# Graph kernel: the last four groups of sweep three are added and normed from on-chip tiles, and groups are summed six batches sooner

## Chip, core and metric

The kernel runs on one core of one Trainium2 chip. The metric is the time of one execution on the device in microseconds (us), as the median of three runs.

## The reference

Two graph layers on 50,000 nodes with 64 features and 50,000 edges, sorted by destination. The first layer sends normed features along weighted edges three times and averages; the second is attention over each source's edges, followed by a GRU cell.

```python
h = relu(layernorm(x))                       # [50000, 64]
out = h / 4
for _ in range(3):                           # the three sweeps
    h = segment_sum(h[src] * w[:, None], dst, N)
    out = out + h / 4
x = x + out
h2 = relu(layernorm(x))                      # the second norm
feat = [h2[src], edge_attr, h2[dst]]         # attention over the edges of a source
e = exp(score(feat) - segment_max(...)); msg = segment_sum(alpha * lin(h2[dst]), src)
result = x + where(deg > 0, gru(h2, msg), h2)
```

## The kernel before, in words

The kernel is written with raw engine queues and semaphores: each engine has its own block of code, and what stands first in a queue is done first. Nodes and edges are padded to 392 tiles of 128 rows each. Eight tiles are a group, so there are 49 groups, numbered 0 to 48.

**A sweep** (three in all) takes 112 batches of seven steps. For each batch VectorE builds seven one-hot matrices (`hots`, L1398), and TensorE multiplies them with gathered rows into PSUM (L898 opens the batch, L900 is the 14 passes, L902 closes it). GpSimd gathers the rows of the edges' sources, eight gathers of 128 rows for each group (L519); after the eight gathers of one group it waits for the landing of the group before and signals it (L574; L576 for the last). `hots` of batch b waits until TensorE is done with batch b-4. When a group of nodes is complete in PSUM, ScalarE scales it into one of four tiles `Y[m]`, m = g % 4 (`empty`, L674), and stores that tile to memory as `t_y[k+1]` (L677).

**The end of sweep three.** `bigt` holds x plus the first sweeps' sums of all nodes (added by `partial`, between batches 10 and 58). To this the result of sweep three must be added. SyncE loads group g of `t_y[3]` into one of two tiles `XR` (`y4_load`, L456, whose address is two groups behind: it waits until group g-2 has been added). `second_norm(g)` on VectorE waits for that load, adds (L1426) and takes the statistics of the eight tiles (L1430). When the last group of a chunk is in, 19 short instructions (L1157 to L1444) compute the chunk's scale and shift and write them beside the rows. The chunks are bounded by `LN2 = (0, 13, 26, 39, NC)`, with NC = 49: three chunks of 13 groups and one of 10. SyncE stores each finished chunk of 66-wide rows to `t_xr` (`rows_store`, L461). VectorE sums group g after the hots of batch (399 + 8g) // 7 + 9 of sweep three at the earliest, groups 0 to 40 in this way, the others after the last hots.

**After sweep three**, five queues begin the exchange stage. ScalarE computes relu of each group into `H2` (L699; two tiles, so group g waits for the store of group g-2 and for its sum with x). VectorE adds x to it (`default_rows`, L1469). SyncE stores both (L495 to `t_h2`, L497 to `out`), then loads rows of `t_h2` back (L505 once, L484 for each batch) with the relative indices (L473). TensorE turns node rows into edge rows by 112 batches of products with one-hots (L948), ScalarE copies them out and stores them to `t_dst` (L716, L720), one store waiting for the one before. At the same time GpSimd gathers 392 tiles from `t_xr`, which it may begin only when all chunks of rows have been stored. Its queue then waits for the last store to `t_dst`, and the attention stage begins: 56 batches in which GpSimd gathers (L519) and scatters (L523).

## Time and profile before

| what | us |
|---|---|
| median of three runs | 3479.58 (3478.7 to 3489.2) |
| profiled execution, its own time | 3482.05 |
| its span, first to last instruction | 3480.3 |
| sweep three | about 1310 to 1851 |
| from the end of sweep three to the first exchange batch | 1851 to 1883 |
| exchange stage | 1883 to 2411 |
| attention stage | 2411 to 3480 |

All times inside the profile are counted from the start of its span. A row of the timeline has its start, its length, engine and line, operation, tiles and how many instructions were merged (x7); in brackets stands how long the engine was idle ahead of it and what released it. A row of the chain has its start, its length and what the end of the program hung on in that time. The letters q (SPq, ACTq) mark the issuing of a transfer and not its run.

### The profile page before, as it was taken

To read this page: it belongs to the slowest core of one execution; us is meant where nothing else is said; L and a number is where in the kernel's file an instruction comes from. 1 tells how busy PE (TensorE), PEld (TensorE's weight loads), DVE (VectorE), ACT (ScalarE), POOL (GpSimd) and SP (SyncE) were. 2 spreads that over 40 slices of the span, in tenths; PEclk is the share of its full clock that TensorE was granted. 3 is DMA by queue.
4 is the path that set the end of the run, shared out by engine and by line. 5 is a ranking of instruction groups with operands and counts; after the bars stand their busy time and mean duration, and the time that the engine had idled before them with its cause. 6 is when DMAs were issued, how large, how long until landed. Compare 5 with 4: busy or idle time off the path is not lost.

```text
span 3480.3 us, 54513 instructions
## 1 busy us (share of the span) xinstructions
PE 2326.3 (67%) x11346; PEld 2069.5 (59%) x11347; DVE 2131.5 (61%) x6979; ACT 1192.2 (34%) x4176; POOL 2347.2 (67%) x2372
## 2 busy tenths in 40 slices
PE   3224777776787876677774667886767666666664
PEld 1214777775777775666673556775655555555553
DVE  6997555554555545998784222111777777777776
ACT  7860111111111111111114663112555554555553
POOL 0006777776777766777773777776677777777775
PEclk7555555555555555555555555555887788778777
DMA  7029222221222223774448999886111111111110
GB/s 158 1 76 146 53 50 53 50 53 43 50 53 50 54 56 95 211 211 136 140 143 237 260 260 228 205 211 141 22 25 24 23 24 25 24 24 25 25 23 16
DMA packets 457319, 322.25 MB, mean 93 GB/s; under 512 B 320145, under 2 KB 354446, under 8 KB 457138
## 3 DMA queue, kind: packets, MB, share of 16 engines
q1 hardware_dynamic: 243122, 176.17, 19.0%
q0 software_dynamic: 75328, 76.20, 12.1%
q10 hardware_dynamic: 138688, 68.17, 6.8%
q14 instruction: 154, 1.26, 0.1%
q8 instruction: 27, 0.44, 0.1%
HBM read 191.73 MB, written 136.45 MB: 94 GB/s over the span
## 4 chain that ended last, share of the span: by engine, by line
POOL 38%; issue 21%; DMA 19%; PE 6%; DVE 3%; SPq 2%; ACT 1%; POOLq 1%; ACTq 0%; DVEq 0%
POOL space L519 29%; POOL out_dram L523 9%; DMA space<-t_y,srct_i 7%; DMA space<-t_h 6%; PE psum L900 4%; DMA t_dst<-work 3%; DMA t_dst<-space 3%; PE psum L948 1%; DMA space<-t_dst,lst 1%; SPq L482 1%; DVE scr L1562 1%; SPq L480 1%; PE psum L995 0%; ACT space L782 0%; DVE scr L1553 0%
## 5 line engine op out<-in xcount | busy, mean ns | idle before, releaser
L519 POOL DMA_INDIRECT space<-t_y,srct_i x1176 | 1158.4, 985 | 604.6 <-issue 327.4
L900 PE MATMUL psum<-space 128*128 x4704 | 1089.9, 424 | 0.1
L900 PEld LDWEIGHTS psum<-space 128*128 128x128 f32 x4704 | 1028.8, 330 | 15.6 <-issue 0.2
L1398 DVE TENSOR_SCALAR space<-iota_n,drel,space 128x128 f32<-128x128 f32 x2352 | 643.9, 361 | 527.5 <-PE psum L902 519.0
L674 ACT ACTIVATE space<-psum,space 128x64 f32<-128x64 f32 x1176 | 257.4, 330 | 1360.4 <-PE psum L902 1360.3
L523 POOL DMA_INDIRECT out_dram<-scr,lst x392 | 417.3, 1064 | 139.1 <-issue 118.3
L519 POOL DMA_INDIRECT big<-t_xr,lst x392 | 387.1, 988 | 177.2 <-issue 133.2
L519 POOL DMA_INDIRECT space<-t_dst,lst x392 | 377.1, 962 | 119.5 <-issue 116.1
L948 PE MATMUL psum<-space 128*128 x1568 | 363.3, 425 | 0.0
L948 PEld LDWEIGHTS psum<-space 128*128 128x128 f32 x1568 | 342.8, 330 | 4.9
L976 PE MATMUL psum<-rhs,work 128*128 128x144 f32 x784 | 244.6, 409 | 150.9 <-ACT work L761 150.9
L898 PE MATMUL psum<-zeros_b 128*128 128x64 bf16 x336 | 78.1, 233 | 392.4 <-POOLq L574 224.3
L898 PEld LDWEIGHTS psum<-zeros_b 128*128 128x128 bf16 x336 | 35.2, 105 | 461.5 <-issue 461.5
L976 PEld LDWEIGHTS psum<-rhs,work 128*128 128x128 f32 x784 | 194.0, 294 | 164.7 <-issue 138.2
L995 PE MATMUL psum<-rhs_n,space 128*128 128x320 f32 x784 | 232.0, 446 | 38.5 <-DVE space L1576 19.3
L1576 DVE TENSOR_TENSOR space<-psum,bias_n 128x320 f32<-128x320 f32 x392 | 190.7, 491 | 69.2 <-PE psum L995 54.3
L977 PE MATMUL psum<-rhs_e,work 113*128 113x144 f32 x784 | 228.6, 387 | 0.0
L1480 DVE TENSOR_SCALAR space<-space,node_of 128x896 f32<-128x896 bf16 x112 | 80.1, 715 | 241.2 <-DMA space<-t_rel 240.8
L995 PEld LDWEIGHTS psum<-rhs_n,space 128*128 128x128 f32 x784 | 145.0, 192 | 110.1 <-ACT space L740 32.6
L977 PEld LDWEIGHTS psum<-rhs_e,work 113*128 113x128 f32 x784 | 191.5, 288 | 0.0
L964 PE MATMUL psum<-ident,space 128*128 128x128 f32 x392 | 69.1, 329 | 161.4 <-DMA space<-t_dst,lst 161.4
L964 PEld LDWEIGHTS psum<-ident,space 128*128 128x128 f32 x392 | 52.8, 166 | 188.1 <-issue 176.1
(383 smaller groups left out, 2943.7 us busy)
## 6 DMA issues: line engine op xcount, KB each, us to landing
t_y<-space ACTq DMA_DIRECT2D x147, 256.0 KB, 2.4
space<-t_h SPq DMA_DIRECT2D x113, 256.0 KB, 3.2
work<-t_y SPq DMA_DIRECT2D x98, 256.0 KB
space<-t_rel SPq DMA_DIRECT2D x112, 224.0 KB, 3.9
space<-t_y,srct_i POOLq DMA_INDIRECT x1176, 2.5
t_dst<-space ACTq DMA_DIRECT2D x57, 256.0 KB
t_dst<-work ACTq DMA_DIRECT2D x56, 256.0 KB, 4.0
t_y<-space SPq DMA_DIRECT2D x49, 256.0 KB, 2.1
```

What stands on the lines that cost most here:

```text
L519: pool.indirect_dma_start(out=dst_ap, out_offset=None, in_=table, in_offset=bass.IndirectOffsetOnAxis(ap=idx, axis=0)).then_inc(s, 16)
L523: pool.indirect_dma_start(out=table, out_offset=bass.IndirectOffsetOnAxis(ap=idx, axis=0), in_=src_ap, in_offset=None, bounds_check=bound, ...
L674: S.activation(Y[m][:, i * D:(i + 1) * D], acc[:, (GC * m + i) * D:(GC * m + i + 1) * D], ACT.Copy, scale=scale[:, bass.ds(c, 1)]).then_in ...
L898: T.matmul(acc[:, bass.ds(off[2 * B], D)], zeros_b, zeros_b[:, 0:D], start=True, stop=False)
L900: T.matmul(acc[:, bass.ds(off[B + i], D)], hotf[m][:, i * P:(i + 1) * P], ring_w[:, bass.ds(off[i], D)], start=False, stop=False)
L948: T.matmul(acc[:, bass.ds(off[i], D)], hotf[m][:, i * P:(i + 1) * P], ring_h[:, bass.ds(off[B + i], D)], start=False, stop=False)
L964: mm = T.transpose(psT[i // 4][:, (i % 4) * P:(i % 4 + 1) * P], G4[k][:, i * WG:i * WG + P], ident[:, :])
L976: T.matmul(o, ftS[h][:, i * P:(i + 1) * P], rhs1[:, :], start=True, stop=False)
L977: T.matmul(o, eaT[h][:, :], rhs_e[:, i * H1:(i + 1) * H1], start=False, stop=True).then_inc(at_h, 1)
L995: T.matmul(banks[i % 3][:, 0:5 * D], ftG[k % 2][:, i * P:(i + 1) * P], rhs_n[:, :], start=True, stop=True).then_inc(gr_m, 1)
L1398: v.tensor_scalar(hotf[m][:, i * P:(i + 1) * P], iota_n[:, :], drel[:, c:c + 1], wst[:, c:c + 1], ALU.is_equal, ALU.mult).then_inc(s.hot, 1)
L1576: v.tensor_tensor(gates[k % 2][:, i, :], banks[i % 3][:, 0:5 * D], bias_n[:, :], ALU.add).then_inc(gr_p, 1)
```

## The change

Five things are altered. `LN2` gets one more bound, so the last chunk of 10 groups becomes one of 6 (39 to 44) and one of 4 (45 to 48). In sweep three ScalarE no longer stores groups 45 to 48; they stay in `Y[1]`, `Y[2]`, `Y[3]` and `Y[0]`, and VectorE adds them from there, waiting for ScalarE's count alone. SyncE loads only groups 0 to 44 and stores the chunk of six right behind the last load. In sweep three the sum of group g may come after the hots of batch (399 + 8g) // 7 + 3 instead of + 9, for groups 0 to 44. And the last sum, with its norm, now stands ahead of the first two `default_rows`, which it followed before. ScalarE's loop is twelve turns shortened to eleven with the twelfth written out.

```diff
-LN2 = (0, 13, 26, 39, NC)
+LN2 = (0, 13, 26, 39, NC - 4, NC)
...
-            for g in range(NC):
+            for g in range(NC - 4):
                 y4_load(g)
                 if g - 2 in LN2[1:]:
                     rows_store(LN2.index(g - 2) - 1)
+            rows_store(len(LN2) - 3)
...
+                    if k == 2 and stays:
+                        return
                     act.wait_ge(s.out, GC * g + 5 * GC)
                     act.dma_start(grouped(t_y[k + 1], g), by_group(Y[m])).then_inc(s.s[m], 16)
...
-                dve.wait_ge(n_ld[m], 16 * (g // 2 + 1))
                 rows_g = bigt[:, g * GC:(g + 1) * GC, 0:D]
-                v.tensor_tensor(rows_g, rows_g, XR[m].rearrange("p (t f) -> p t f", f=D), ALU.add).then_inc(n_x, 1)
+                if g < NC - 4:
+                    dve.wait_ge(n_ld[m], 16 * (g // 2 + 1))
+                    y4 = XR[m]
+                else:
+                    dve.wait_ge(SW[2].out, GC * (g + 1) + 4 * GC)
+                    y4 = Y[g % 4]
+                v.tensor_tensor(rows_g, rows_g, y4.rearrange("p (t f) -> p t f", f=D), ALU.add).then_inc(n_x, 1)
...
-                while b >= 2 * NQ + 59 and normed[0] < NC and 2 * NQ + (NT + 7 + GC * normed[0]) // B + 9 <= b:
+                while b >= 2 * NQ + 59 and normed[0] < NC and 2 * NQ + (NT + 7 + GC * normed[0]) // B + 3 <= b and normed[0] < NC - 4:
                     second_norm(normed[0])
-            for g in range(normed[0], NC - 1):
+            for g in range(normed[0], NC):
                 second_norm(g)
...
-            for g in range(2):
-                default_rows(g)
-            second_norm(NC - 1)
-            for g in range(2, NC):
+            for g in range(NC):
                 default_rows(g)
```

On SyncE's queue, from the store of the third chunk of rows on, there stood before (t_xr is the table of normed rows, space<-t_y a load of sweep three's result, t_h the table `t_h2`):

```order
L461 DMA t_xr<-big 128x13x528
L456 DMA space<-t_y 128x512 x7
L495 DMA t_h<-work 128x512
L497 DMA out_dram<-work 128x8x64
L495 DMA t_h<-work 128x512
L497 DMA out_dram<-work 128x8x64
L461 DMA t_xr<-big 128x10x528
L495 DMA t_h<-work 128x512
L497 DMA out_dram<-work 128x8x64
L495 DMA t_h<-work 128x512
L497 DMA out_dram<-work 128x8x64
L505 DMA space<-t_h 128x512
```

The same stretch of SyncE's queue in the changed kernel (whose lines are numbered one higher from here on):

```order
L456 DMA space<-t_y 128x512 x3
L461 DMA t_xr<-big 128x6x528
L496 DMA t_h<-work 128x512
L498 DMA out_dram<-work 128x8x64
L496 DMA t_h<-work 128x512
L498 DMA out_dram<-work 128x8x64
L461 DMA t_xr<-big 128x4x528
L496 DMA t_h<-work 128x512
L498 DMA out_dram<-work 128x8x64
L496 DMA t_h<-work 128x512
L498 DMA out_dram<-work 128x8x64
L506 DMA space<-t_h 128x512
```

Four loads are gone, and the store of ten groups has become one of six ahead of the exchange stage and one of four at the old place.

On VectorE, around the hots of the last two batches of sweep three, there stood before (space<-iota_n,drel are the hots, big<-big,space a sum, tl<-big the statistics):

```order
L1444 SCALAR_TENSOR_TENSOR big<-tl 128x104
L1398 TENSOR_SCALAR space<-iota_n,drel,space 128x128 x7
L1426 TENSOR_TENSOR big<-big,space 128x8x64
L1430 BN_STATS tl<-big 128x6 x8
L1398 TENSOR_SCALAR space<-iota_n,drel,space 128x128 x7
L1426 TENSOR_TENSOR big<-big,space 128x8x64
L1430 BN_STATS tl<-big 128x6 x8
L1426 TENSOR_TENSOR big<-big,space 128x8x64
```

At the same place in the changed kernel (L1406 is the hots, L1439 the sum, L1457 the last instruction of a norm):

```order
L1406 TENSOR_SCALAR space<-iota_n,drel,space 128x128 x7
L1439 TENSOR_TENSOR big<-big,space 128x8x64
L1443 BN_STATS tl<-big 128x6 x8
L1165 TENSOR_TENSOR tl<-tl 128x48
...
L1457 SCALAR_TENSOR_TENSOR big<-tl 128x48
L1406 TENSOR_SCALAR space<-iota_n,drel,space 128x128 x7
L1439 TENSOR_TENSOR big<-big,space 128x8x64
```

The norm of 104 columns (the third chunk) that stood two batches before the end has moved to seven batches earlier, and a norm of 48 columns stands between the last two batches.

At the end of VectorE's sums there stood before (L1469 is `default_rows`):

```order
L1430 BN_STATS tl<-big 128x6 x8
L1469 TENSOR_TENSOR work<-big,work 128x512 x2
L1426 TENSOR_TENSOR big<-big,space 128x8x64
L1430 BN_STATS tl<-big 128x6 x8
L1157 TENSOR_TENSOR tl<-tl 128x80
```

And in the changed kernel (L1482 is `default_rows`):

```order
L1439 TENSOR_TENSOR big<-big,space 128x8x64
L1443 BN_STATS tl<-big 128x6 x8
L1165 TENSOR_TENSOR tl<-tl 128x32
...
L1457 SCALAR_TENSOR_TENSOR big<-tl 128x32
L1482 TENSOR_TENSOR work<-big,work 128x512 x5
```

The last norm is 32 columns wide instead of 80, and the first two sums with x now follow it.

## Rows read from the trace of the kernel before

**Rows 1.** The page: the chain that ended last, by engine.

```profile
POOL 38%; issue 21%; DMA 19%; PE 6%; DVE 3%; SPq 2%; ACT 1%; POOLq 1%; ACTq 0%; DVEq 0%
```

**Rows 2.** Busy time by stage: stretch, length, engines, granted clock, DMA share, GB/s.

```profile
1883.00:2411.00 528.00, 385.87 (x1793) 357.72 (x1793) 107.42 (x155) 184.89 (x457) 381.33 (x386) 0.50 0.92 229
2411.00:3480.00 1069.00, 690.09 (x3202) 574.71 (x3202) 761.24 (x2781) 539.95 (x1684) 796.29 (x786) 0.78 0.12 23
```

**Rows 3.** The chain in order of time, 1795 to 1885 us.

```profile
1830.74 6.10 DMA space<-t_y,srct_i
...
1874.29 4.43 DMA space<-t_h
```

**Rows 4.** The timeline of TensorE at the end of sweep three and after it.

```profile
1814.59 0.23 PE L898 MATMUL psum<-zeros_b 128*128 128x64 bf16 x1
...
1837.10 0.23 PE L898 MATMUL psum<-zeros_b 128*128 128x64 bf16 x1 [5.20 <-POOLq L576]
...
1843.55 0.23 PE L898 MATMUL psum<-zeros_b 128*128 128x64 bf16 x1 [3.00 <-issue]
...
1850.38 0.24 PE L911 MATMUL psum<-zeros_b 128*128 128x64 bf16 x1
...
1883.32 0.23 PE L946 MATMUL psum<-zeros_b 128*128 128x64 bf16 x1 [4.30 <-DMA space<-t_h]
```

**Rows 5.** The timeline of SyncE's issues, 1760 to 1910 us.

```profile
1831.10 0.45 SPq L461 DMA_DIRECT2D t_xr<-big  x1
1834.24 20.54 SPq L456 DMA_DIRECT2D space<-t_y  x7
...
1866.13 0.38 SPq L461 DMA_DIRECT2D t_xr<-big  x1
```

**Rows 6.** Transfers by issue, 1780 to 1870 us: size, median us to landing.

```profile
t_xr<-big SPq DMA_DIRECT2D x1, 3432.0 KB, 12.3
```

**Rows 7.** The timeline of VectorE, 1780 to 1905 us.

```profile
1791.56 1.88 DVE L1398 TENSOR_SCALAR space<-iota_n,drel,space 128x128 f32<-128x128 f32 x7
...
1821.77 0.34 DVE L1157 TENSOR_TENSOR tl<-tl 128x104 f32<-128x104 f32 x1
...
1827.62 0.35 DVE L1444 SCALAR_TENSOR_TENSOR big<-tl 128x104 f32<-128x104 f32 x1
...
1844.00 0.69 DVE L1426 TENSOR_TENSOR big<-big,space 128x512 f32<-128x512 f32 x1 [6.95 <-DMA space<-t_y]
1844.73 1.11 DVE L1430 BATCH_NORM_STATS2 tl<-big 128x6 f32<-128x64 f32 x8
...
1860.70 0.30 DVE L1157 TENSOR_TENSOR tl<-tl 128x80 f32<-128x80 f32 x1
...
1865.73 0.31 DVE L1444 SCALAR_TENSOR_TENSOR big<-tl 128x80 f32<-128x80 f32 x1
```

**Rows 8.** The timeline of ScalarE, 1820 to 1910 us.

```profile
1850.60 1.75 ACT L674 ACTIVATE space<-psum,space 128x64 f32<-128x64 f32 x8 [8.15 <-PE psum L902]
...
1852.79 10.81 ACT L699 ACTIVATE work<-big 128x64 f32<-128x64 f32 x32 [0.43 <-ACT space L674]
1875.35 5.41 ACT L699 ACTIVATE work<-big 128x64 f32<-128x64 f32 x16 [11.74 <-DMA t_h<-work]
```

**Rows 9.** The timeline of GpSimd, 1780 to 1910 us.

```profile
1810.35 0.95 POOL L519 DMA_INDIRECT space<-t_y,srct_i  x1 [0.30 <-issue]
...
1875.38 0.95 POOL L519 DMA_INDIRECT big<-t_xr,lst  x1 [43.70 <-DMA t_xr<-big]
```

**Rows 10.** The timeline of GpSimd where the exchange stage ends.

```profile
2411.73 0.94 POOL L519 DMA_INDIRECT space<-t_xr,fix_idx  x1 [15.72 <-DMA t_dst<-space]
```

**Rows 11.** The chain in order of time, 1760 to 1785 us, at the second chunk's store.

```profile
1768.75 7.37 DMA space<-t_y,srct_i
```

**Rows 12.** The end of sweep two: GpSimd's last gather, TensorE's last instruction.

```profile
1293.98 0.94 POOL L519 DMA_INDIRECT space<-t_y,srct_i  x1 [0.30 <-issue]
...
1308.42 0.24 PE L911 MATMUL psum<-zeros_b 128*128 128x64 bf16 x1
```

More of the change, by code:

```diff
@@ L662, in _, with empty @@
                 scale = dinv2 if k < 2 else dlast
-                def empty(g, m, w, u):
+                def empty(g, m, w, u, stays):
                     act.wait_ge(s.done, w & 127)
@@ L681, in _, with four @@
                 act.sem_inc(s.out, 4 * GC)
-                with act.Fori(0, 12) as t:
+                def four(t, stays):
                     _, ws = nc.values_load_multi_w_load_instructions(done_t[0:1, bass.ds(4 * t, 4)], engines=(ACTE,),
@@ L685, in _ @@
                     for m in range(4):
-                        empty(4 * t + m, m, ws[m], t)
+                        empty(4 * t + m, m, ws[m], t, stays and m > 0)
+                with act.Fori(0, 11) as t:
+                    four(t, False)
+                four(11, True)
                 _, ws = nc.values_load_multi_w_load_instructions(done_t[0:1, 48:49], engines=(ACTE,), min_val=1, max_val=NQ, skip_runtime_bounds_check_because=COUNTED)
-                empty(48, 0, ws[0], 12)
+                empty(48, 0, ws[0], 12, True)
             def relu(g):
```

## The prediction, made before the changed kernel was run

> **What bounds the kernel now.** I first read the chain that ended last by engine [rows 1]: GpSimd leads, so GpSimd's gathers and scatters pace most of the time. I then cut the span at the stage bounds [rows 2] and read the one place that the change touches, the handover from sweep three to the exchange stage, queue by queue.
>
> In sweep three GpSimd gathers without a gap, one gather each 0.95 + 0.30 = 1.25 us [rows 9], so 10 us for a group; TensorE needs a batch each 3.42 us (the last two batches ran from 1843.55 to 1850.38 [rows 4]), and a group is 112/49 = 2.29 batches, some 8 us. So TensorE waits for gathers, and can make up a delay of some 2 us for each group.
>
> At the end of the sweep this is what happened. VectorE finished the norm of the third chunk at 1827.97, and SyncE issued its 3432 KB store at 1831.10 [rows 5, 7]. That was 0.36 us behind the last gather, which started at 1830.74 and took 6.10 us to land [rows 3]. TensorE began batch 109 at 1837.10, released by GpSimd's last signal, and then stood for 3.00 us ahead of batch 110 for no reason that the profile shows [rows 4]. It closed the sweep at 1850.62. In sweep two no such store runs: from the start of the last gather, 1293.98, to TensorE's last instruction, 1308.42 + 0.24, there were 14.7 us [rows 12], against 19.9 in sweep three (1830.74 to 1850.62).
>
> After the sweep (call its end E = 1850.6) ScalarE empties group 48 and runs four groups of relu without a gap, 10.81 us or 2.70 each [rows 8]. VectorE must sum group 48 and do a norm of 80 columns, done at 1866.04 [rows 7], so SyncE stores the last ten groups of rows at 1866.13 [rows 5]. All that SyncE issues after it goes through the same queue: ScalarE waited 11.74 us, till 1875.35, for the store of `H2` to land [rows 8], and the load that opens the exchange went out at 1874.29 and took 4.43 us [rows 3]. The first exchange batch ran at 1883.32 [rows 4], E + 32.7. GpSimd began its 392 gathers at 1875.38 [rows 9], E + 24.8, after 43.70 us of waiting. The exchange stage then takes 528 us and the attention stage 1069 us [rows 2]; GpSimd is ready 15.72 us ahead of the last store to `t_dst` [rows 10]. So the store chain, not GpSimd, ends the exchange stage, and what the first exchange batch gains, the end gains, as long as GpSimd's start does not fall back by more than 15.7 us against it.
>
> **The change, part by part.**
>
> *Sums six batches sooner.* This moves work, and removes none. The hots of batch 103 start at 1791.56 [rows 7]. Group 38 and the norm of 104 columns (1821.77 to 1827.97, 6.2 us) now follow these, so VectorE is 6.2 us late from about 1802. Its hots are some three batches, 10 us, ahead of TensorE, so that is covered; without the cover it would cost the 6.2. SyncE's store of the third chunk follows its load of group 41, which waits for the sum of group 39, so it goes out at about 1805 instead of 1831. It needs 12.3 us [rows 6] and so lies on the gathers of group 46, the last of which starts at 1810.35 [rows 9]. The second chunk's store shows what that does: a gather beside it took 7.37 us to land [rows 11]. So group 46 lands by about 1817.8 and batch 105, which started at 1814.59 [rows 4], starts 3.2 us late. From there 4 batches of 3.5 us bring batch 109 to 1831.8, and that batch waits for the last gather anyway. Price 0, with 2 to 3 us of cover left.
>
> *Group loads behind that store.* The load of group 42 was issued at 1834.24 behind the store and its sum ran at 1844.00, with VectorE idle for 6.95 us [rows 5, 7]. The same now happens near batch 108: that store runs until about 1818, the sum is due at about 1816, so VectorE waits some 2 us, inside its lead. Price 0.
>
> *Last gather.* It starts at 1830.74 in both. The chunk of six groups is normed after the hots of batch 110, which wait for batch 106 (1814.6 or 1817.8 and two batches of 3.5: 1822 to 1825); with hots, sum and norm, 1.9 + 1.8 + 4.5, that is 1830 to 1833, so its 1584 KB store (264 KB a group) goes out within some 2 us of the last gather, as it did before (0.36). With no collision the sweep ends at 1830.74 + 14.7 = 1845.4, a gain of 5.2; with the full one it ends as before, gain 0. Issued 0 to 2 us behind the last gather and half as long, it is nearer to the clean case, and I take 0.8 us of extra landing and 0.5 of the 3.00 us stall. **Gain 3.9, ends 0 and 5.2.** The hots of batch 111 are then built by about 1835 and needed at about 1842: the added norm ahead of them costs nothing, and would cost all beyond these 7 us.
>
> *Group 48 on chip, norm of its own.* From E: ScalarE's eight copies end at E + 1.8 [rows 8]; the sum and its statistics take 0.69 + 1.11 [rows 7], E + 3.7. The norm took 6.2 us at 104 columns and 5.3 at 80 [rows 7]. Carried on in a line this is 3.6 at 32 columns; were it all fixed cost, 5.3. I take 4.2, for the instructions are short and mostly fixed: E + 7.9. The Trainium skill, "VectorE: DVE Perf Modes", section "The TRN2 errata — SBUF-src ops pay a fixed extra latency per instruction", says that each short VectorE instruction carries a fixed part whatever its width, which speaks against splitting a norm; by its fitted (N + 151) cycles at 0.96 GHz, 19 instructions of 32 columns are an estimated 3.6 us. That would bring the first exchange batch 0.6 us sooner than the sum here has it.
>
> The first two `default_rows` now follow this norm: E + 8.6 and E + 9.4. ScalarE's third group of relu waits for the first, so ScalarE stands from E + 7.3 to E + 8.7, then 2.7 to E + 11.5. The store of the second `H2` tile is issued only after the first output store, at E + 9.2; before, landings were quick enough that relu ran on without a gap [rows 8], so it lands by E + 12. Relu of the fourth group ends at E + 14.8, its store and output store follow, and the opening load goes out at E + 16.2 instead of E + 23.7. From there to the first batch there were 9.0 us (1874.29 to 1883.32); with 4.43 of it a landing in a queue that had a 2640 KB store in it, I take 7.9. So the first batch is at **E + 24.1 instead of E + 32.7, gain 8.6**. Ends: 10.4 if landings and norm are at their best, 3.3 if the norm costs 5.3, the second `H2` store lands behind the row store (4 us more) and the opening still needs 9.0.
>
> *GpSimd's start.* The store of four groups is 1056 KB, at 12.3 us for 3432 KB about 3.8 us; issued at E + 10, landed at E + 14 or 15, against E + 24.8. It gains as much as the batches or more, so the reserve of 15.7 us stays. Four stores and four loads of 256 KB vanish beside the path. Exchange and attention run the same instructions: 0, with 2 us of scatter for two long stages.
>
> Sum: 3.9 + 8.6 = 12.5. The profiled execution, 3482.05, becomes 3469.55. The median shown, 3479.58, lies 2.47 below the profiled one, so the forecast is 3479.58 - 12.5 = **3467.1**.
>
> **The rivals.**
>
> *The sweep does not end sooner.* The new store of six groups strikes the last gather, or the third chunk's store keeps TensorE late past 1834. What decides is whether group 46 lands after about 1820, and whether the store goes out before 1832. For: a norm always ends near the hots, and [rows 3] shows what a 0.36 us distance costs. Then only 8.6 are left: 3471.0. Chance 0.22. The Trainium skill, "DMA: Bandwidth & Descriptors", section "Queues, rings and completion order", says that each DMA engine takes turns between the queues that have work. By that rule a store on another queue slows a gather whatever the store's length, which speaks for this rival; by it the last gather would again need about 6 us once the store has begun.
>
> *The handshake eats the gain.* The order sum, norm, output, relu, store, load is now one chain, where before two `default_rows` ran ahead. With the lower end of 3.3 and 3.9 of the sweep: 3472.4; with neither, 3476.3. Against it: the wait of 11.74 us behind the long store [rows 8] is far more than what the chain adds. Chance 0.11.
>
> *Slower.* The third chunk's store now lies on two groups that are still being gathered, and GpSimd signals a group only in order. Were its gathers to wait for the whole store and more, GpSimd itself, which has about one group of eight dispatched ahead, would stop: after 1821.6. A stop of GpSimd moves all of the sweep. To pass the gain of 8.6 it must last over 8.6 us, so group 46 must land after about 1830, 20 us after its gather; the longest landing beside such a store was 7.37 [rows 11]. If it happened with 16 us of stop, the time would be 3479.6 + 16 - 8.6 = 3487. Chance 0.07, with room for longer late stages.
>
> *No effect.* If the exchange stage, whose DMA share is 0.92 [rows 2], were set by bytes and by GpSimd's gathers and not by its first batch, an earlier start would be given back: 3479. Against it: the bytes are the same and all start sooner. Counted within the two above.
>
> **How the numbers follow.** Forecast as worked out 0.60, the sweep's end unchanged 0.22, handshake 0.11, slower 0.07. The three runs shown spread over 10.5 us, so about 0.3%, 10.4 us, is what a measurement can tell from no change. The forecast lies 2.1 us beyond it, and the two partial cases inside it. Some of the forecast's own width falls short of 0.3% and some of the first rival's beyond: faster 0.60, same 0.33, slower 0.07. The forecast's bounds are 3479.6 - 17.6 = 3462.0 and 3476.3; with the scatter of the late stages I give 3459.5 to 3477.5.
>
> **What would show it.** Third row store near 1805; last gather still at 1830.7 and landed in 3 to 4 us; no 3 us stall ahead of batch 110; last matmul of the sweep at 1845 to 1847; a norm of 32 columns of about 4 us; ScalarE's wait of 11.74 us gone; opening load at E + 16; GpSimd's first `t_xr` gather at E + 15; first exchange batch near 1871; stages of 528 and 1069 us as before. A GpSimd gap in sweep three, or a longer exchange stage, would prove me wrong.

## The result and the profile after

| kernel | median us | ratio to the kernel before, with its 95% interval |
|---|---|---|
| before, in the same series | 3488.57 (20 runs) | 1 |
| changed | 3473.99 (20 runs) | 0.9973 [0.9962, 0.9984] |
| changed, second series | 12 runs | 0.9979 [0.9966, 0.9992] |
| changed, third series | 11 runs | 0.9983 [0.9974, 0.9992] |

The changed kernel is faster by 9.4, 7.3 and 5.9 us (one less the ratio, times 3488), each good to 3 to 5 us. The two medians of the first series lie further apart, by 14.6 us; its ratio says 9.4, and the two later series (medians 6.2 and 8.0 us apart) agree with that, so I go by the ratios. The forecast was 12.5 us, beyond the 0.3% that was named as the bound; each of the three comes out inside it. The first interval still holds the forecast's 12.5; the other two, which end at 11.9 and 9.1 us, do not. The median of 3473.99 lies in the forecast's range. The profiled execution spans 3467.0 us. Its sweep three began 4.57 us later than before, since sweeps one and two scatter by some us; so times are best counted from sweep three's first gather (1313.34 before, 1317.91 after) or from E, the sweep's end.

SyncE's queue of the changed kernel (start, length, line, operation), to set against [rows 5]:

```profile
1806.83 0.43 SPq L461 DMA_DIRECT2D t_xr<-big  x1
1809.97 17.13 SPq L456 DMA_DIRECT2D space<-t_y  x3
1839.84 0.38 SPq L461 DMA_DIRECT2D t_xr<-big  x1
...
1862.54 0.70 SPq L461 DMA_DIRECT2D t_xr<-big  x1
...
1868.02 0.72 SPq L506 DMA_DIRECT2D space<-t_h  x1
```

The third chunk's store went out at 1806.83 instead of 1831.10, and the opening load at 1868.02 instead of 1874.29.

TensorE at the end of sweep three and the start of the exchange, to set against [rows 4]:

```profile
1814.45 0.23 PE L906 MATMUL psum<-zeros_b 128*128 128x64 bf16 x1 [4.03 <-issue]
...
1820.71 0.23 PE L906 MATMUL psum<-zeros_b 128*128 128x64 bf16 x1 [2.82 <-DVE space L1406]
...
1839.12 0.23 PE L906 MATMUL psum<-zeros_b 128*128 128x64 bf16 x1 [0.34 <-POOLq L577]
...
1845.08 0.23 PE L906 MATMUL psum<-zeros_b 128*128 128x64 bf16 x1 [2.52 <-ACT space L675]
...
1851.91 0.24 PE L919 MATMUL psum<-zeros_b 128*128 128x64 bf16 x1
1871.38 0.21 PE L915 MATMUL psum<-zeros_b 128*128 128x64 bf16 x1 [19.22 <-DMA space<-t_h]
1875.15 0.23 PE L954 MATMUL psum<-zeros_b 128*128 128x64 bf16 x1 [3.56 <-DMA space<-t_h]
```

The rows at 1814.45 and 1820.71 open batches 103 and 104, those at 1839.12 and 1845.08 batches 109 and 110. The first exchange batch is the row at 1875.15. E = 1852.15. The stall ahead of batch 110 is still there, with 2.52 us in place of 3.00.

The chain that ended last, at the last gather and at the opening of the exchange, to set against [rows 3]:

```profile
1835.33 3.52 DMA space<-t_y,srct_i
...
1868.02 3.27 DMA space<-t_h
```

The last gather landed clean, in 3.52 us where it had taken 6.10.

VectorE from the norm of group 48 (`[6.92 <-ACT` is the idle time ahead of the sum), to set against [rows 7]:

```profile
1853.92 0.69 DVE L1439 TENSOR_TENSOR big<-big,space 128x512 f32<-128x512 f32 x1 [6.92 <-ACT space L675]
1854.65 1.11 DVE L1443 BATCH_NORM_STATS2 tl<-big 128x6 f32<-128x64 f32 x8
1855.79 0.21 DVE L1165 TENSOR_TENSOR tl<-tl 128x32 f32<-128x32 f32 x1
...
1859.90 0.22 DVE L1457 SCALAR_TENSOR_TENSOR big<-tl 128x32 f32<-128x32 f32 x1
1860.27 1.30 DVE L1482 TENSOR_TENSOR work<-big,work 128x512 f32<-128x512 f32 x2
```

The norm of 32 columns took 1855.79 to 1860.12, 4.3 us. ScalarE, to set against [rows 8]:

```profile
1853.73 5.42 ACT L707 ACTIVATE work<-big 128x64 f32<-128x64 f32 x16
1861.08 2.76 ACT L707 ACTIVATE work<-big 128x64 f32<-128x64 f32 x8 [1.93 <-DVE work L1482]
1864.09 2.76 ACT L707 ACTIVATE work<-big 128x64 f32<-128x64 f32 x8 [0.25 <-issue]
```

The wait of 11.74 us is gone; the new one, for the first output sum, is 1.93 us. GpSimd's first gather from `t_xr` and the end of the exchange stage, to set against [rows 9, 10]:

```profile
1868.47 0.94 POOL L520 DMA_INDIRECT big<-t_xr,lst  x1 [32.14 <-DMA t_xr<-big]
...
2398.24 0.94 POOL L520 DMA_INDIRECT space<-t_xr,fix_idx  x1 [7.44 <-DMA t_dst<-space]
```

### The profile page after: what moved, and what is told of

Read it like the earlier page. It is cut to its first block, busy times and chain, and to the rows that moved or that the text cites. A ratio compares the mean times of both kernels' runs of the same rounds, so it can differ in the third digit from the quotient of the medians.

```text
span 3467.0 us, 54378 instructions
## 1 busy us (share of the span) xinstructions
PE 2327.6 (67%) x11346; PEld 2071.0 (60%) x11347; DVE 2129.2 (61%) x6998; ACT 1191.7 (34%) x4176; POOL 2353.3 (68%) x2372
## 4 chain that ended last, share of the span: by engine, by line
POOL 39%; issue 20%; DMA 17%; PE 9%; DVE 4%; SPq 1%; ACT 1%; POOLq 1%; ACTq 0%; DVEq 0%
POOL space L520 28%; POOL out_dram L524 11%; DMA space<-t_y,srct_i 6%; DMA space<-t_h 5%; PE psum L908 4%; PE psum L956 2%; DMA t_dst<-space 2%; DMA t_dst<-work 2%; DVE space L1406 1%; SPq L483 1%; SPq L481 1%; PE psum L1003 0%; PE psum L906 0%; DVE big L1420 0%; DVE big L1419 0%
## 5 line engine op out<-in xcount | busy, mean ns | idle before, releaser
L1406 DVE TENSOR_SCALAR space<-iota_n,drel,space 128x128 f32<-128x128 f32 x2352 | 642.1, 359 | 525.1 <-PE psum L910 516.7
L520 POOL DMA_INDIRECT space<-t_dst,lst x392 | 381.4, 973 | 119.5 <-issue 119.5
```

Of the source, the lines that this page charges most:

```text
L520: pool.indirect_dma_start(out=dst_ap, out_offset=None, in_=table, in_offset=bass.IndirectOffsetOnAxis(ap=idx, axis=0)).then_inc(s, 16)
L1406: v.tensor_scalar(hotf[m][:, i * P:(i + 1) * P], iota_n[:, :], drel[:, c:c + 1], wst[:, c:c + 1], ALU.is_equal, ALU.mult).then_inc(s.hot, 1)
```

## Where the gain is and where it shrinks

The same marks were read from the profile of every kernel below. "First batch" and "end of exchange" are counted from sweep three's first gather; E from the start of the last gather; "gathers" is the sum of the 392 of attention that read `t_dst`, and "slow" how many of these took 1.38 us or more. A stage of one profile scatters, so columns count for more than a row does.

| kernel | E, from last gather | GpSimd starts, from E | first batch | end of exchange | attention | gathers (slow) |
|---|---|---|---|---|---|---|
| before | 19.9 | 24.8 | 570.0 | 1098.4 | 1068.6 | 377.1 (1) |
| before_again | 19.4 | 24.8 | 568.8 | 1095.0 | 1069.3 | 376.6 (1) |
| changed | 16.8 | 16.3 | 557.2 | 1080.3 | 1068.8 | 381.4 (13) |
| after_again | 16.8 | 16.3 | 557.1 | 1084.6 | 1072.0 | 380.7 (13) |
| after_third | 16.8 | 16.3 | 557.4 | 1088.8 | 1071.9 | 380.7 (11) |
| lag_only | 15.2 | 24.8 | 564.7 | 1102.2 | 1068.3 | 378.3 (1) |
| chip_only | 19.4 | 23.1 | 567.3 | 1100.1 | 1070.3 | 381.5 (12) |
| one_chunk | 14.4 | 21.5 | 560.8 | 1097.0 | 1069.2 | 376.8 (0) |
| between | 16.8 | 17.1 | 559.1 | 1094.6 | 1072.4 | 380.8 (12) |
| hold_six | 14.4 | 16.3 | 554.5 | 1086.8 | 1072.3 | 381.4 (12) |
| hold_again | 14.7 | 16.3 | 555.1 | 1089.7 | 1073.5 | 380.5 (12) |
| late_rows | 14.4 | 23.0 | 557.6 | 1091.3 | 1071.8 | 381.1 (13) |
| pause24 | 16.8 | 41.0 | 583.4 | 1113.4 | 1065.4 | 376.4 (0) |
| chunks_only | 20.0 | 23.5 | 568.3 | 1104.5 | 1072.1 | 381.1 (13) |
| before_19 | 19.4 | 24.8 | 569.3 | 1105.7 | 1070.6 | 382.1 (13) |
| after_34 | 16.9 | 16.4 | 557.3 | 1089.3 | 1070.5 | 379.2 (9) |
| hold_34 | 14.4 | 16.5 | 555.6 | 1089.1 | 1071.5 | 380.7 (9) |
| pause100 | 17.3 | 117.3 | 660.4 | 1192.0 | 1066.5 | 374.9 (0) |
| hold_gap34 | 14.8 | 16.4 | 556.4 | 1085.6 | 1067.2 | 375.5 (0) |
| hold_gap15 | 14.4 | 16.4 | 555.3 | 1088.9 | 1066.8 | 375.2 (0) |

Up to the first exchange batch a kernel repeats within about 1 us, and there the change is worth 12.2 us (569.4, the mean of three kernels with that order, less 557.2). What arrives at the end is 6 to 9 us. The exchange stage itself runs from 523 to 538 us with no order among the kernels, which makes single profiles hard to compare: a loss or gain of 1 or 2 us in it would not be seen. The attention column and its slow gathers have an order, and that is the part of the loss that can be placed.

## The experiments

My theory after the result was that all of the gain arises ahead of the first exchange batch and that something later takes a part of it. The rivals were: the gain was never there; the exchange stage gives it back; the attention stage is slower.

**How still the measurement is.** The kernel before, unedited:

> The kernel before once more, unchanged: it tells how far two executions of one program differ by stage. Both theories expect the stages counted from sweep three's first gather to repeat within 1 us up to the end of the sweep (last gather at 517.4 us, sweep's end 19.9 us after it, first exchange batch 32.7 us after that), and the exchange stage at 528 us within 6 us. Ratio 1.000.

Measured: 0.9998 [0.9986, 1.0009]. The changed kernel, unedited:

> The changed kernel once more, unchanged. Theory (the gain lies in the handover alone): sweep's end 15 to 17 us after the last gather, first exchange batch 23 us after the sweep's end, 12 to 13 us gained there; the exchange stage, 523.1 us in the first profile against 528.4 before, differs by chance and comes out anywhere from 522 to 529. Rival (the earlier start also shortens the exchange stage): 523 again, and 528 again in the repeat of the kernel before. Ratio 0.996 to 0.998.

Measured: 0.9979 [0.9966, 0.9992]. The three series of the changed kernel differ by 0.1%, which is more than a third of the effect.

**One part alone: sums sooner.**

```diff
-... + 9 <= b:
+... + 3 <= b:
```

> Of the change only the sums up to six batches sooner; all 49 groups are stored, loaded and normed in four chunks as before. Theory (two parts, each worth about what was forecast): the store of the third chunk no longer meets the last gather, so the sweep ends 14.7 us after it, 5 us sooner; the handover stays 31 to 33 us; ratio 0.9985. Rival (the lag gives nearly all, because sums and loads are what the last norm waits for): handover under 26 us, ratio 0.997.

Measured: 0.9989 [0.9978, 1.0000]. The sweep ended 4.4 us sooner and the handover stayed (E + 31.6 for 32.4).

**One part alone: groups 45 to 48 on chip**, with the sums nine batches behind, as before (`+ 9 <= b` in the changed kernel).

> Of the change only the four groups kept on chip and the norm of their own; sums as late as before (nine batches). Theory: the third chunk's store again meets the last gather and holds up the loads of groups 42 to 44, so sweep's end 19 to 20 us after the last gather, and VectorE sums four groups and norms twice after the sweep: handover 29 to 31 us, ratio 0.999. Rival (keeping the groups on chip gives its gain by itself): handover 23 to 24 us, ratio 0.9975.

Measured: 1.0001 [0.9992, 1.0011]. The third chunk's store went out at 1833.85, and the last gather was struck as before; the sums of groups 39 to 47 then lay behind the sweep and ate the rest (first batch E + 29.9). So the two parts need each other: 4.7 and 2.1 us at the first batch alone, 12.2 together (569.4 less 564.7, 567.3 and 557.2).

**The stall ahead of batch 110.** The six groups' store is held until the sweep has ended:

```diff
+            sp.wait_ge(SW[2].done, NQ)
             rows_store(len(LN2) - 3)
```

> The changed kernel, but SyncE holds the store of the six groups until TensorE has ended sweep three. Theory (what was missing of the 5.2 us at the sweep's end is a stall of TensorE beside that store, 2.5 us in both profiles of the changed kernel, and not the landing of the last gather): no wait over 1 us ahead of the last two batches, sweep's end 14.7 us after the last gather instead of 16.8; handover 23 to 24 us, GpSimd's start unchanged at 16.3 us. Rival (the stall has another cause): 16.8 us again.

Measured: 0.9963 [0.9949, 0.9976], and in a second series 0.9969 [0.9957, 0.9982]:

> The kernel that holds the store of six groups until the sweep has ended, a second time, for its first timing rests on 5 executions. Theory: the sweep's end 14.4 us after the last gather again, 2.4 us before the changed kernel's, and a ratio 0.0005 to 0.0007 under that of the changed kernel in this call. Rival: its first ratio, 0.9963, was scatter, and it equals the changed kernel.

Its TensorE at batches 109 to 111:

```profile
1840.97 0.23 PE L907 MATMUL psum<-zeros_b 128*128 128x64 bf16 x1 [0.34 <-POOLq L578]
1841.12 3.24 PE L909 MATMUL psum<-space 128*128 x14
1844.15 0.26 PE L911 MATMUL psum<-zeros_b 128*128 128x64 bf16 x1
1844.51 0.23 PE L907 MATMUL psum<-zeros_b 128*128 128x64 bf16 x1
```

The stall is gone, and the sweep ends 14.4 us after the start of its last gather, about as sweep two does (14.7, [rows 12]). So the stall belongs to the store that runs beside it. The row of the changed kernel names ScalarE as releaser, the row of before names nothing; the store is what both have in common. ScalarE can be ruled out: here batch 110 began at 1844.51, long before ScalarE's copies, which began at 1844.45 and took 1.75 us, were done.

The traces also show where the time goes. Between two batches TensorE's own queue reads the next batch's offsets from a table, in two reads (`TENSOR_LOAD`, L899 and L901; L891 in the kernel before, L900 in hold_six). A row gives how many there were, the shortest, middle and longest duration in ns, and when the first and last began. Ahead of batch 110 in the changed kernel, both reads; in its batches 105 to 109; ahead of batches 103 and 104; ahead of batch 110 in the kernel before; and in hold_six:

```profile
L899 PEldq TENSOR_LOAD <-scr x1: 2536/2536/2536, 1840.4 to 1840.4; - x1
L901 PEldq TENSOR_LOAD <-scr x1: 1529/1529/1529, 1843.1 to 1843.1; - x1
...
L899 PEldq TENSOR_LOAD <-scr x5: 1102/1107/1108, 1822.0 to 1836.7; - x5
...
L899 PEldq TENSOR_LOAD <-scr x1: 3748/3748/3748, 1808.3 to 1808.3; - x1
L899 PEldq TENSOR_LOAD <-scr x1: 3397/3397/3397, 1816.2 to 1816.2; - x1
...
L891 PEldq TENSOR_LOAD <-scr x1: 4001/4001/4001, 1838.4 to 1838.4; - x1
...
L900 PEldq TENSOR_LOAD <-scr x3: 1102/1102/1103, 1838.6 to 1845.8; - x3
```

The reads take 1.10 and 0.54 us where no store of rows runs, and 2.54 and 1.53 beside the store of six groups: 2.4 us more, which is the stall. Beside the store of 3432 KB the first read takes 3.4 to 4.0 us. In all of sweep three the first read takes over 2 us four times in the kernel before and six times in the changed one, each time while a store of rows was under way. What in the read the store slows stays open.

**No chunk of six** (one last store of ten groups, sums still from on-chip tiles):

```diff
-LN2 = (0, 13, 26, 39, NC - 4, NC)
+LN2 = (0, 13, 26, 39, NC)
...
-            rows_store(len(LN2) - 3)
```

> The changed kernel without the extra chunk: four groups stay on chip and sums come early, but the last ten groups are normed and stored together, 2640 KB, after the last sum. Theory (the size of the last store is worth more than the width of the norm): the norm costs 1 us more, SyncE's issues behind the store slow down as before, first exchange batch 28 to 29 us after the sweep's end instead of 23.1, GpSimd's start at 20 to 22 us; the sweep itself ends 14.7 us after the last gather, for no store runs there. Rival (the handover follows sums and norm alone): 24 to 25 us.

Measured: 0.9973 [0.9964, 0.9982]. The first batch is at E + 28.2 in place of E + 23.0: one norm of 80 columns with its store of 2640 KB costs the handover 5.2 us. About 1 us of it is the norm (5.3 us for 4.3), the rest the store. SyncE behind it:

```profile
1862.79 0.71 SPq L461 DMA_DIRECT2D t_xr<-big  x1
...
1867.07 2.86 SPq L495 DMA_DIRECT2D t_h<-work  x1
1869.97 1.25 SPq L497 DMA_DIRECT2D out_dram<-work  x1
1871.26 1.60 SPq L505 DMA_DIRECT2D space<-t_h  x1
```

And the same three issues in the changed kernel, behind the store of 1056 KB:

```profile
1866.87 0.34 SPq L496 DMA_DIRECT2D t_h<-work  x1
1867.60 0.37 SPq L498 DMA_DIRECT2D out_dram<-work  x1
...
1868.02 0.72 SPq L506 DMA_DIRECT2D space<-t_h  x1
```

They take 1.3 to 2.9 us in place of 0.34 to 0.72. Half of the 5.2 us comes back at the sweep's end, which has no stall (14.4), and its attention has no slow gather.

**Two output sums ahead of the last norm**, as the kernel before has it:

```diff
-            for g in range(normed[0], NC):
+            for g in range(normed[0], NC - 1):
...
-            for g in range(NC):
+            second_norm(NC - 1, lambda: [default_rows(g) for g in range(2)])
+            for g in range(2, NC):
```

`second_norm` runs the two sums behind the statistics of group 48 and ahead of its norm.

> The changed kernel with the first two sums of x and relu put between the last sum and its norm. Theory (the handshake of the first two groups was a cost of 1.9 us of ScalarE's time): ScalarE runs four groups of relu on end, first exchange batch 21 to 22 us after the sweep's end instead of 23.1; GpSimd starts at 19 to 20 us instead of 16.3, inside its reserve. Rival (the norm is what the opening load waits for): 26 us or more.

Measured: 0.9976 [0.9967, 0.9986]. ScalarE ran four groups of relu on end, but then waited 4.75 us for a store of `H2` behind the rows' store, and the first batch came at E + 24.0. The 1.93 us that the changed order makes ScalarE stand are no loss.

**The rows' last store behind the opening load**, in hold_six:

```diff
-                if i == 2:
-                    rows_store(len(LN2) - 2)
...
                     sp.dma_start(by_group(ring[:, 0:GW]), grouped(t_h2, 0)).then_inc(ex_h0, 16)
+                    rows_store(len(LN2) - 2)
```

> The same holding kernel with the last store of rows (four groups) issued after the load that opens the exchange stage. Theory (the first batch waits for SyncE's queue, the reserve of GpSimd covers the rest): opening load 1 to 2 us sooner, first batch 21 to 22 us after the sweep's end instead of 23.2, GpSimd's start at 21 to 22 us instead of 16.3, reserve ahead of the attention stage 5 us smaller, time 1 us below hold_again. Rival (GpSimd's later gathers lie beside the last stores to t_dst and slow them): exchange stage longer by 2 us or more, time equal or above.

Measured: 0.9969 [0.9958, 0.9979], no better than holding the six groups alone. The opening load went out at E + 15.9, as in hold_six (the order of issue had cost it nothing), the store then lay ahead of the first batch's own load, and the first batch came at E + 24.5 in place of 23.2; GpSimd started 6.7 us later.

**Is a microsecond at the first batch one at the end?** 34 maxima on VectorE behind the last norm, and 139 of them:

```diff
+            for _ in range(34):
+                link(v.tensor_tensor(XR[0], XR[0], XR[0], ALU.max))
```

> The changed kernel with 34 idle additions of 0.72 us on VectorE, 24.5 us, between the last norm and the first sum of x and relu: a known dose on the handover. It leaves the outputs alone. Theory (what the first exchange batch gains or loses, the end gains or loses in full): first batch 47.5 us after the sweep's end, time 24.5 us above the changed kernel, ratio to the kernel before 1.0043 if the changed kernel stands at 0.9975. Rival (the exchange stage gives part of an earlier start back, as 12 us gained there against 7 to 12 measured at the end would allow): 17 to 20 us above, ratio 1.002 to 1.003.

Measured: 1.0027 [1.0018, 1.0037]; the first batch moved by 26.2 us against the changed kernel, and the total by some 17.

> The changed kernel with 139 idle additions on VectorE between the last norm and the first sum of x and relu, some 101 us, outputs untouched: the dose of pause24 four times over. So far the eight timed kernels lie on a slope of about 0.8 us at the end for each 1 us by which the first exchange batch moved. Theory A (a constant share is given back in the later stages): first batch 102 us later than in the changed kernel, time 80 us above it, ratio to the kernel before 1.020. Theory B (the first batch's move passes on in full, and what was missing was a fixed 2 to 6 us, or scatter): time 100 us above, ratio 1.026 to 1.027.

Measured: 1.0252 [1.0239, 1.0265]: 103 us at the first batch, 94 to 96 at the end. Both end 8 to 9 us short, each good to 4 or 5 us. A share that is given back would be short by four times as much in the second; a fixed amount fits. Both have short attention stages (1065.4 and 1066.5, where the three profiles of the changed kernel have 1070.9 on average) and none of the slow gathers. That is some 5 of the 8 to 9 us; the rest is not placed.

**The third timing** of the changed kernel, beside one_chunk, between and pause24:

> The changed kernel a third time, beside the others of this call. Both theories: first exchange batch 23.1 us after the sweep's end, ratio 0.997 to 0.998; it settles only the size of its own gain.

Measured: 0.9983 [0.9974, 0.9992].

**The slow gather.** In the attention stage of the changed kernel one gather of `t_dst` in 28 takes 1.43 us in place of 0.95:

```profile
2619.59 1.43 POOL L520 DMA_INDIRECT space<-t_dst,lst  x1 [0.30 <-issue]
2693.23 1.43 POOL L520 DMA_INDIRECT space<-t_dst,lst  x1 [0.31 <-issue]
2767.19 1.43 POOL L520 DMA_INDIRECT space<-t_dst,lst  x1 [0.30 <-issue]
2841.11 1.42 POOL L520 DMA_INDIRECT space<-t_dst,lst  x1 [0.31 <-issue]
```

They stand 73.6 to 74.0 us apart: four batches, one turn of the loop that the stage is written as. Counting GpSimd's gathers and scatters from the start of attention they are numbers 162, 218, 274 and 330 of 785, 56 apart (28 gathers and 28 scatters). Every kernel with the added norm and no idle instructions has them at these numbers (106, 162 and so on, here and there with one missing); the kernels with four chunks and no idle instructions don't. GpSimd's lines in the attention stage of the changed kernel (count, busy us, mean ns, idle before):

```profile
L524 POOL DMA_INDIRECT out_dram<-scr,lst x392 | 412.0, 1051 | 140.3 <-issue 118.3 <-DVE scr L1610 22.1
L520 POOL DMA_INDIRECT space<-t_dst,lst x392 | 381.4, 973 | 119.5 <-issue 119.5
```

And of the kernel before:

```profile
L523 POOL DMA_INDIRECT out_dram<-scr,lst x392 | 417.3, 1064 | 139.1 <-issue 118.3 <-DVE scr L1600 20.8
L519 POOL DMA_INDIRECT space<-t_dst,lst x392 | 377.1, 962 | 119.5 <-issue 116.1 <-DVE scr L1600 3.4
```

The gathers (second rows) are 4.3 us slower, but the scatters (first rows) 5.3 us quicker, so in this pair of profiles GpSimd has no more to do and attention is as long. Over the groups of kernels that are compared below, the slow gathers go with 3.9 us more of gathers and 2.2 us less of scatters (414.3 for 416.5): part of what they cost seems to be given back there, and the columns, not this pair, show the loss.

The added norm puts 19 more instructions ahead of the attention in VectorE's program. That, or the moved data, is the cause; one_chunk, which has the moved data without the added norm and has no slow gather, already speaks for the norm. First the norm without the data path: only `LN2` is changed in the kernel before.

> The kernel before with the last ten groups' norm split at group 45 and nothing else: the sums and norms stay nine batches behind and every sum is stored and loaded. Its VectorE program has one norm (19 instructions) more ahead of the attention. If the place of the attention's instructions in VectorE's program is what slows one gather in 32 there: the 392 gathers of attention sum to 380.5 to 381.5 us in place of 377, with one of 1.43 us in every turn of the loop, and attention is 1070 to 1073 us in place of 1069. If that slow gather comes from data that stayed on chip or from the earlier sums: 377 us and 1069 us. The first exchange batch: the last norm is of 32 columns in place of 80, but its rows' last store is also smaller (32 columns in place of 80), so 0 to 5 us sooner. Total by the first theory 0 to 3 us below the kernel before, by the second 1 to 5 us below.

Measured: 1.0003 [0.9993, 1.0012], with slow gathers at the same numbers. Then neither, only 19 idle instructions:

```diff
                 if b == 3:
                     edge_tables()
+                if 30 <= b < 49:
+                    link(v.memset(col(C_C), 0.0))
```

> The kernel before with 19 one-column memsets on VectorE in sweep one, one a batch, in a column that nothing reads; nothing else is changed, and they lie beside the gathers that set the sweep. By the theory of VectorE's program: gathers of attention 380.5 to 381.5 us with one of 1.43 us in every turn, attention 1070 to 1073 us, and a total 1 to 4 us above the kernel before. By the rival (the slow gather belongs to the change's data path): 377 us, 1069 us, and no difference. The first exchange batch stands where it stood by both.

Measured: 1.0010 [1.0001, 1.0019], 3.5 us slower than the kernel before. Its attention by GpSimd's lines, and two of its gathers:

```profile
L523 POOL DMA_INDIRECT out_dram<-scr,lst x392 | 411.8, 1050 | 141.7 <-issue 118.2 <-DVE scr L1602 23.5
L519 POOL DMA_INDIRECT space<-t_dst,lst x392 | 382.1, 975 | 119.5 <-issue 119.5
```

```profile
2793.09 1.43 POOL L519 DMA_INDIRECT space<-t_dst,lst  x1 [0.30 <-issue]
...
2867.61 1.43 POOL L519 DMA_INDIRECT space<-t_dst,lst  x1 [0.30 <-issue]
```

These are numbers 274 and 330 again. So 19 memsets in sweep one, which compute nothing, give the attention stage of the kernel before the slow gathers of the changed one, and the change's data path is not their cause.

**Other lengths.** 34 memsets at the same place, in the changed kernel and in hold_six:

> The changed kernel with 34 such memsets in sweep one, which gives VectorE's program ahead of the attention the length it has in the kernel with the pause of 34 maxima. By the theory of VectorE's program: gathers of attention 375.5 to 377 us with no slow one, attention 1065 to 1068 us, first exchange batch as in the changed kernel (557 us after sweep three's start), and a total 3 to 6 us below the changed kernel, ratio to the kernel before 0.996. By the rival: 381 us, 1070 to 1072 us, ratio 0.9975.

Measured: 0.9970 [0.9958, 0.9982], and

> The kernel that holds the six groups' store until sweep three has ended, with the same 34 memsets. By the theory of VectorE's program it has both gains: first exchange batch at 555 us after sweep three's start, gathers of attention 376 us, and 15 us below the kernel before, ratio 0.9955. By the rival it repeats that kernel without memsets: ratio 0.9966.

Measured: 0.9965 [0.9954, 0.9976]. Both expectations missed: nine slow gathers remained, now at 176, 232, 288 and so on, and attention took 1070.5 and 1071.5 us. So the count alone does not decide. Then the memsets at another place, in hold_six, in VectorE's idle time ahead of the sum of group 48:

```diff
+                    if g == NC - 1:
+                        for _ in range(34):
+                            link(v.memset(col(C_C), 0.0))
                     dve.wait_ge(SW[2].out, GC * (g + 1) + 4 * GC)
```

> The kernel that holds the six groups' store, with 34 one-column memsets on VectorE ahead of its wait for group 48, where it stands idle for some 7 us in the changed kernel (34 of some 0.1 us are 3 to 5 us), so the first exchange batch should stay at 555 us after sweep three's start. The 34 stand nearly where the pause of 34 maxima stood, so VectorE's program has that kernel's length and order. If the place in the program decides: gathers of attention 375.5 to 377.5 us with no slow one in every turn, attention 1065 to 1068 us, some 15 to 17 us below the kernel before, ratio 0.9955. If the slow gather hangs on something else (34 memsets in sweep one did not remove it): 379 to 382 us, 1070 to 1073 us, ratio 0.9966.

Measured: 0.9955 [0.9942, 0.9969]. And 15 of them:

> The same with 15 memsets in place of 34, a third length. By the theory of the place the slow gathers either vanish or come at other gathers than those of the kernels without memsets (numbers 106, 162, 218 and so on); by the rival (the change's data path) they stand at the same numbers. First exchange batch 555 us after sweep three's start by both; ratio 0.9955 without them, 0.9966 with them.

Measured: 0.9948 [0.9936, 0.9961], the best kernel of the study, 18 us below the kernel before. VectorE of hold_gap34 at that place, and GpSimd's lines of its attention:

```profile
1845.44 4.21 DVE L1440 MEMSET cols<- 128x1 f32 x34
1850.42 0.69 DVE L1443 TENSOR_TENSOR big<-big,space 128x512 f32<-128x512 f32 x1 [0.78 <-ACT space L676]
```

```profile
L525 POOL DMA_INDIRECT out_dram<-scr,lst x392 | 416.3, 1062 | 140.3 <-issue 118.2 <-DVE scr L1614 22.0
L521 POOL DMA_INDIRECT space<-t_dst,lst x392 | 375.5, 958 | 119.5 <-issue 119.5
```

The memsets are hidden (0.78 us of waiting left), no slow gather remains, the gathers take 375.5 us, and attention 1067 us where hold_six had 1072.3 and 1073.5. Idle instructions made the kernel faster by some 4 to 6 us (0.9966 for the mean of the two series of hold_six, 0.9955 and 0.9948 with them; the single intervals overlap, and it is the attention stage, some 6 us shorter in both, that bears it out). What in VectorE's program makes a gather of GpSimd slow (how its code is brought in, or where the two meet in time) stays open: no run separates these.

## Why the prediction was right, and where it was wrong

**Third row store, 1805.** 1806.83, less the 4.57 that sweep three began later: 1802.3. Right, 3 us early.

**Group 46 late by 3.2 us, made up by batch 109: price 0.** Right in the sum, by another way. Group 46 did land late, 7.0 us after the start of its last gather (forecast 7.4), but TensorE was not waiting for it: it stood 4.03 us ahead of batch 103 and 2.82 ahead of batch 104, for its own reads of the offset table (3.75 and 1.83 us, then 3.40) beside the store. The row of batch 104 names the hots of L1406, but its own had been built at 1803.88 to 1805.77. lag_only and one_chunk show the same 4.03 and 4.05 ahead of batch 103, beside the same store. Batch 105 began 5.1 us late and not 3.2. Batch 109 still began 3.8 us after the last gather, but batch 108 had ended 0.1 us before that gather landed: of the 2 to 3 us of cover nothing was left.

**Sweep's end, gain 3.9 of 0 to 5.2.** Measured 2.8 (19.4 to 19.9 down to 16.8). The last gather landed clean, 3.52 us, so 0.8 was booked there for nothing, but the stall ahead of batch 110 shrank only from 3.00 to 2.5 where 0.5 was booked. hold_six showed that it goes with the store, and the rows of `TENSOR_LOAD` that it is the table reads beside it.

**Rival: sweep's end unchanged.** It did not come about, and in part by luck: the store was 4.5 us behind the last gather (1839.84 against 1835.33) and not 0 to 2, because the hots ahead of its norm wait for batch 106, which was itself 5.1 us late. That put it out of the gather's way but not out of TensorE's. The rule of the Trainium skill, "DMA: Bandwidth & Descriptors", section "Queues, rings and completion order", that was set beside it was not put to the test in the changed kernel, as the two transfers did not meet. chip_only, where they do (a store of 3432 KB at 1833.85, the last gather at 1834.51), bears it out for a gather beside a store: TensorE began batch 109 at 1841.92, 7.4 us after that gather's start in place of 3.8, and the sweep's end is at 19.4 us as before.

**Norm of 32 columns, 4.2 us.** Measured 4.3.

**Handover, E + 24.1 for E + 32.7.** Measured E + 23.0, with E + 23.2 and 23.3 in the other profiles: 1.1 better than forecast, as the opening load went out at E + 15.9 and the rest took 7.1. Gain at the first batch: 12.2 us against 12.5. That these are so near is in part luck, as the sweep's end gave 1.1 less than forecast and the handover about as much more. **GpSimd's start, E + 14 or 15:** E + 16.3, because the store of four groups took 5.9 us from issue to release and not 3.8; without effect, as the reserve stayed 7.4 us or more.

**Rivals: handshake, and a stop of GpSimd.** ScalarE's new wait was 1.93 us, forecast 1.4; GpSimd's gathers ran on through the sweep's end with no gap.

**"Exchange and attention run the same instructions: 0, with 2 us of scatter."** This is the step that failed. The instructions are the same, but not their place in VectorE's program, and with the norm added ahead of them one gather in 28 takes half as long again, in the stage that GpSimd paces: its gathers take 381.1 us on average in place of 377.2, while the scatters give 2.2 us back. The price at the end is the 3.5 us [0.3, 6.6] of before_19; in the attention column the kernels with 12 or so slow gathers have 1071.6 us on average (the ten rows with 11 to 13 in the table), before, before_again, lag_only and one_chunk 1068.9, and the four clean ones with idle instructions 1066.5. 12.2 less 3.5 is 8.7 us, in reach of the 9.4, 7.3 and 5.9 measured; their mean, 7.5, leaves 1 us or so that no run places. So the verdict: up to the first batch the mechanism held and the sum was right, with two terms off that cancelled; a term that was put at 0 was some -3 (2.7 by the attention column, 3.5 by before_19), and that took the result from just beyond 0.3% to just inside it. That 0.60 was put on the side beyond, with the forecast only 2.1 us past the bound, was too much for a sum with no term for the unseen.

The scatter of the exchange stage (523 to 538 us) was also put too low with 2 us for both late stages; the median of many runs averages it. And one bound of the forecast counts it twice: the best gains named are 10.4 and 5.2, together 15.6, so that 17.6 and 3462.0 hold the 2 us of scatter already, which the range then adds again.

## What to carry to other kernels

Work that stays the same can still change its time when code ahead of it grows: compare the stages behind an edit line by line, by mean duration, before they are booked at 0, all lines of the engine that paces them and not the slower one alone, and try a few idle instructions in idle time when a loop is paced by another engine. A large store beside the last batches of a stage costs twice, once at the gathers that it meets and once at TensorE's reads of its table; hold it until the stage has ended if a few us of its own cover exist. Where a forecast lies near the bound of what can be told, the chance should be near even.

## What the hardware showed that was not expected

- A gather of GpSimd of 0.95 to 0.99 us took 1.42 to 1.45 us at the same numbers in all three profiles of the changed kernel and in the other kernels with the added norm, 56 operations apart, and 19, 34 or 15 one-column memsets on VectorE brought it, moved it or removed it.
- TensorE stood for 4.03 us at a batch of sweep three beside the store of 3432 KB, and for 2.5 us beside one of 1584 KB: its queue's read of a table of offsets took up to 4.0 us in place of 1.10, while a store of rows ran. Without the store the stall is gone.
- Two parts that gave 4.7 and 2.1 us at the first batch alone gave 12.2 together.
